# Edge-message selections split between VectorE and ScalarE in a graph layer on one core

## The edit

A selection was one VectorE instruction (equal, then times the weight). Now one VectorE tensor-tensor comparison writes four unweighted selections into a new buffer `pick`, 32 of them per chunk in place of 128 selections, and four ScalarE copies with a per-row scale turn them into `sel`. The window of destinations and weights (`win`) is copied in two halves of eight messages rather than at once. Buffers `Er` and `Rr` go from three slots to two, and `wAs` moves in memory.

```diff
-        Er = sb("Er", [P, P1, 2 * D], f32, c0)
-        Rr = sb("Rr", [P, P1, 2 * D], f32, c0)
+        Er = sb("Er", [P, 2, 2 * D], f32, c0)
+        Rr = sb("Rr", [P, 2, 2 * D], f32, c0)
...
+        pick = sb("pick", [P, U, P], f32, cm)
...
+            def weigh(turn, q):
+                after(act, "picked", 4 * turn + q)
+                for k in range(q * QU, (q + 1) * QU):
+                    A(sel[:, k, :], pick[:, k, :], ACT.Copy, scale=win[:, 0, k:k + 1]).then_inc(s["selections"], 1)
...
-            def turn_act(sort_turn, start, finish):
+            def turn_act(turn, sort_turn, start, finish, follow=True):
+                weigh(turn, 2)
                 if finish is not None:
                     mix_gelu(finish)
                 if sort_turn is not None:
-                    for j in range(BATCH[1][0], SORT):
+                    for j in range(*BATCH[1]):
+                        values(sort_turn, j)
+                weigh(turn, 3)
+                if sort_turn is not None:
+                    for j in range(*BATCH[2]):
                         values(sort_turn, j)
                 mix_sqrt(start, finish=finish is not None)
                 for j in range(*BATCH[0]):
                     if j == 4:
                         mix_norm(start)
+                        if follow:
+                            weigh(turn + 1, 0)
                     if sort_turn is not None:
                         values(sort_turn + 1, j)
                 mix_x1T(start)
+                if follow:
+                    weigh(turn + 1, 1)
...
-            def window(at):
-                v.tensor_copy(win[:, :, :], rec[:, :, ds(at * U, U)]).then_inc(s["window_ready"], 1)
+            def window(at, h):
+                v.tensor_copy(win[:, :, h * HU:(h + 1) * HU], rec[:, :, ds(at * U + h * HU, HU)]).then_inc(s["window_ready"], 1)
...
-            def select(k):
-                TS(sel[:, k, :], iota, win[:, 1, k:k + 1], win[:, 0, k:k + 1], ALU.is_equal, ALU.mult).then_inc(s["selections"], 1)
+            def select(turn, q):
+                after(dve, "window_ready", 2 * turn + q // 2)
+                after(dve, "message_product", turn * U + (q + 1) * QU - 1 - U)
+                TTo(pick[:, q * QU:(q + 1) * QU, :], iota.unsqueeze(1).broadcast_to([P, QU, P]),
+                    win[:, 1, q * QU:(q + 1) * QU].unsqueeze(2).broadcast_to([P, QU, P]), ALU.is_equal).then_inc(s["picked"], 1)
...
-                    if k < HU:
-                        select(k + HU)
+                    if k == 0:
+                        after(dve, "selections", (turn - 1) * U + U - 1)
+                        window(at, 1)
+                    if k in (1, 3):
+                        select(turn, 2 + k // 2)
...
-                        after(dve, "selections", turn * U + U - 1)
-                        window(then)
+                        after(dve, "selections", turn * U + HU - 1)
+                        window(then, 0)
...
-                    if follow is not None and k >= HU + 2:
-                        if k == HU + 2:
-                            after(dve, "window_ready", turn + 1)
-                            select(0)
-                            select(1)
-                        select(k - HU)
+                    if follow is not None and k in (HU + 2, HU + 5):
+                        select(turn + 1, 0 if k == HU + 2 else 1)
```

More of the change, by code:

```diff
@@ L104, in gps_layer @@
         qT = sb("qT", [P, P1, D], f32, c0)
+        wAs = sb("wAs", [P, 2, 4 * D], f32, c0)
         srci = sb("srci", [P, EC], i32, c0)
@@ L120, in gps_layer @@
         cm = ExitStack()
-        wAs = sb("wAs", [P, 2, 4 * D], f32, cm)
         wms = sb("wms", [P, 2, 2, D], f32, cm)
@@ L201, in gps_layer @@
         credit = {"elu_parts": 1, "kq_ready": P1, "q_transposed": P1, "qT_copied": 1, "pass1_stored": P1,
-                  "sort_product": SORT, "message_product": U, "message_added": 8, "mix_y_read": 1,
+                  "sort_product": SORT, "message_product": U, "selections": U, "message_added": 8, "mix_y_read": 1,
                   "mix_record_used": 1, "r_xT_copied": 2, "r_logits_product": 2, "r_logits": 2,
@@ L210, in gps_layer @@
                  "x_transposed xT_copied support_product support_copied kq_product v_product v_copied "
-                 "chunk_sorted records_ready window_ready indices_ready selections mix_record_in mix_product "
+                 "chunk_sorted records_ready window_ready indices_ready picked mix_record_in mix_product "
                  "mix_denominator mix_reciprocal mix_quotient mix_bn1 mix_bn2 mix_stats1 mix_deviations "
@@ L469, in elu_parts @@
                 after(act, "kq_product", t)
-                after(act, "kq_ready", t - P1)
-                A(Er[:, t % P1, :], bkq[:, :], ACT.Exp)
-                A(Rr[:, t % P1, :], bkq[:, :], ACT.Relu).then_inc(s["elu_parts"], 1)
+                after(act, "kq_ready", t - 2)
+                A(Er[:, t % 2, :], bkq[:, :], ACT.Exp)
+                A(Rr[:, t % 2, :], bkq[:, :], ACT.Relu).then_inc(s["elu_parts"], 1)
             def v_copy(t):
@@ L512, in _ @@
                 values(TL, j)
+            weigh(0, 0)
+            weigh(0, 1)
             def front_act(turn):
@@ L572, in turn_act @@
                 mix_x1T(start)
+                if follow:
+                    weigh(turn + 1, 1)
             act.wait_ge(s["columns_in"], 16)
-            turn_act(2 * TL - 1, 0, None)
+            turn_act(TL - 1, 2 * TL - 1, 0, None)
             with act.Fori(TL, (NCH - 1) * TL) as turn:
-                turn_act(turn + TL, turn - TL + 1, turn - TL)
-            with act.Fori((NCH - 1) * TL, NCH * TL) as turn:
-                turn_act(None, turn - TL + 1, turn - TL)
+                turn_act(turn, turn + TL, turn - TL + 1, turn - TL)
+            with act.Fori((NCH - 1) * TL, NCH * TL - 1) as turn:
+                turn_act(turn, None, turn - TL + 1, turn - TL)
+            turn = NCH * TL - 1
+            turn_act(turn, None, turn - TL + 1, turn - TL, follow=False)
             mix_gelu(TT - 1)
@@ L763, in kq_ @@
                 after(dve, "q_transposed", t - P1)
-                STT(kq[:, r, :], Er[:, r, :], 1.0, Rr[:, r, :], ALU.min, ALU.add).then_inc(s["kq_ready"], 1)
+                STT(kq[:, r, :], Er[:, t % 2, :], 1.0, Rr[:, t % 2, :], ALU.min, ALU.add).then_inc(s["kq_ready"], 1)
             def onehot(turn, b):
@@ L969, in _ @@
             dve.wait_ge(s["support_stored"], 1)
-            window(0)
+            window(0, 0)
             for q in range(4):
                 indices(0, q, 0)
-            after(dve, "window_ready", 0)
-            for k in range(HU):
-                select(k)
+            for q in range(2):
+                select(0, q)
             dve.load(regs[0:HU], btab[0:1, 0:HU])
```

## The program it belongs to

```python
xn = _layernorm(x)
support = xn @ gnn_weight                       # 3125 x 256
msgs = support[src] * edge_weight[:, None]      # 53125 x 256
x = x + segment_sum(msgs, dst, 3125) + gnn_b + mix(xn)   # mix: ELU attention, GELU MLP
x = x + moe(_layernorm(x))                      # top 2 of 16 experts, then layernorm
```

## Where the time went without the edit

| what | value |
|---|---|
| median of 3 runs | 1333.91 us |
| profiled execution: time, span | 1331.52 us, 1329.6 us |
| mean granted TensorE clock | 0.887 |
| busy: PE, PEld, DVE | 1023.2, 744.5, 861.8 us |
| busy: ACT, POOL | 562.5, 744.1 us |
| gathers (line 415, POOL) | 512, first and last start at 140.2 and 868.5 us |
| selections (line 833, DVE) | 512, 171.7 us busy, 356 ns mean |
| message additions (line 901, DVE) | 512, 212.5 us busy, 415 ns mean |
| sort comparisons (line 772, DVE) | 196, 147.8 us busy |

### Its profile

How to read it: one execution, slowest core, us unless ns; L and a number is a source line. 1 busy time by engine, 2 the same in 40 slices (tenths; PEclk the granted TensorE clock), 3 DMA queues, 4 the chain that set the end, 5 groups by cost and what they waited for, 6 DMA issues and landing times.

```text
span 1329.6 us, 20334 instructions
## 1 busy us (share of the span) xinstructions
PE 1023.2 (77%) x4350; PEld 744.5 (56%) x4351; DVE 861.8 (65%) x2560; ACT 562.5 (42%) x1517; POOL 744.1 (56%) x718
## 2 busy tenths in 40 slices
PE   0877589999898879887987687767269999999500
PEld 0555367777676657665765454447146666666300
DVE  7953668788889888798887766764822333232175
ACT  0755255555565455565653222222123333333273
POOL 0452637787677777777777777713224444444212
PEclk9999789999999899899998968855579999999955
DMA  5022213333633334644446545442045566665442
GB/s 193 17 95 83 68 48 105 116 94 107 114 109 106 98 102 128 139 141 124 149 122 151 150 130 150 109 110 79 1 147 189 190 192 190 185 189 162 136 148 76
DMA packets 97991, 164.32 MB, mean 124 GB/s; under 512 B 13939, under 2 KB 66269, under 8 KB 97810
## 3 DMA queue, kind: packets, MB, share of 16 engines
q0 software_dynamic: 30720, 83.93, 23.3%
q1 hardware_dynamic: 67218, 79.78, 18.3%
HBM read 138.96 MB, written 24.70 MB: 123 GB/s over the span
## 4 chain that ended last, share of the span: by engine, by line
PE 42%; DVE 15%; issue 13%; POOL 12%; DMA 10%; DVEq 3%; ACT 3%; SPq 1%; ACTq 0%; POOLq 0%
POOL g L415 11%; PE bank L1488 7%; PE bank L1333 7%; PE bank L1297 7%; DMA g<-support,idxw 7%; PE bank L1473 6%; DMA gx<-xn,gi 3%; PE bank L1273 3%; DVE xa L901 2%; PE bank L1267 2%; PE bank L1480 2%; PE bank L1434 1%; PE bank L1279 1%; DVE sel L833 1%; PE bank L1464 1%
## 5 line engine op out<-in xcount | busy, mean ns | idle before, releaser
L415 POOL DMA_INDIRECT g<-support,idxw x512 | 546.6, 1068 | 194.9 <-issue 142.8
L1333 PE MATMUL bank<-g,sel 128*128 128x256 f32 x1024 | 339.2, 429 | 97.6 <-DMA g<-support,idxw 73.4
L1333 PEld LDWEIGHTS bank<-g,sel 128*128 128x128 f32 x1024 | 190.1, 205 | 194.7 <-DMA g<-support,idxw 107.2
L901 DVE TENSOR_TENSOR xa<-xa,bank 128x256 f32 x512 | 212.5, 415 | 93.4 <-PE bank L1333 77.7
L1297 PE MATMUL bank<-OV,L 128*128 128x256 f32 x832 | 245.7, 396 | 30.0 <-ACT OV L491 19.3
L1297 PEld LDWEIGHTS bank<-OV,L 128*128 128x128 f32 x832 | 159.7, 197 | 67.8 <-ACT OV L491 31.3
L833 DVE TENSOR_SCALAR sel<-cs,win 128x128 f32<-128x128 f32 x512 | 171.7, 356 | 12.5 <-issue 12.2
L489 ACT ACTIVATE OV<-O,wt 128x128 f32<-128x128 f32 x421 | 159.6, 390 | 24.4 <-DVE O L772 24.3
L429 POOL DMA_INDIRECT y_rows<-yo,si x64 | 63.2, 987 | 139.0 <-DVE gi L1157 103.5
L491 ACT ACTIVATE OV<-O,eid 128x128 f32<-128x128 f32 x357 | 139.0, 389 | 0.0
L614 ACT ACTIVATE hT<-bank,b1s 128x128 f32<-128x128 f32 x256 | 73.0, 368 | 121.9 <-PE bank L1480 121.9
(11 more groups left out here) (234 smaller groups left out, 1337.7 us busy)
## 6 DMA issues: line engine op xcount, KB each, us to landing
w2s<-in_w SPq DMA_DIRECT2D x64, 512.0 KB, 3.8
g<-support,idxw POOLq DMA_INDIRECT x512, 2.9
w1s<-in_w SPq DMA_DIRECT2D x16, 512.0 KB, 4.2
mr<-mixrec SPq DMA_DIRECT2D x25, 256.0 KB
w1s<-y_rows SPq DMA_DIRECT2D x4, 1280.0 KB, 10.9
mixrec<-qT SPq DMA_DIRECT2D x25, 128.0 KB, 1.8
xn<-u SPq DMA_DIRECT2D x5, 640.0 KB, 3.3
mixrec<-xr SPq DMA_DIRECT2D x12, 256.0 KB, 2.5
```

What stands on the lines that cost most here:

```text
L415: pool.indirect_dma_start(out=g[:, j, :], out_offset=None, in_=support[:, :], in_offset=bass.IndirectOffsetOnAxis(ap=idxw[:, j:j + 1], axi ...
L901: TTo(xt(b), xt(b), region(turn, k), ALU.add).then_inc(s["message_added"], 1)
L1333: mm(region(turn, k), sel[:, k, :], g[:, k, :], start=True, stop=True).then_inc(s["message_product"], 1)
```

## Expected

The prediction took GpSimd's gathers to set the pace: 1334 us, plus 27 for comparisons holding gathers, minus 10 for shorter index waits, gave 1351, taken as 1349 because comparisons stand singly; range 1328 to 1364 us.

## Timing with the edit

Run time went up by 3.8%.

| what | before | after |
|---|---|---|
| median | 1334.95 us (4 runs) | 1386.53 us (4 runs, 1384.66 to 1389.0) |
| ratio, 95% interval | | 1.0384 (1.0348 to 1.0419) |
| profiled execution: time, span | 1331.52, 1329.6 us | 1384.66, 1382.8 us |
| busy DVE, ACT, POOL | 861.8, 562.5, 744.1 us | 815.7, 711.6, 757.2 us |
| granted TensorE clock | 0.887 | 0.871 |

What follows compares the result with a forecast made beforehand.

Steps and rivals of the forecast that it cites:

- the main term: On the gathers' path: 128 new VectorE comparisons at 0.21 us each add 27 us.
- The step that GpSimd sets the pace between 550 and 700 us, with only 2.7 us of its idle time spent waiting for VectorE: Between 550 and 700 us gathers are busy 116.5 us, idle 34.4 us, mostly a fixed 0.30 us ahead of each.
- The step that a lighter VectorE returns some 10 us of the waits for indices: Over 665 us of messages, less VectorE work returns most index waits, 2.7 us in 150, some 10 us.
- The step that ScalarE takes on 16 copies of 0.39 us a turn and has room for them, entered in the sum as nothing: ScalarE takes 6.2 us more per 21 us turn and has room, though its waits for the mixer may hold some.
- The step that each of the 128 comparisons holds gathers by 0.21 us, 27 us: Gathers lost 9.2 us to 44 comparisons between 550 and 700 us, 0.21 us each; 128 new ones add 27 us.
- The forecast took 2 us off for this: New comparisons stand singly, not in pairs, so the forecast was taken as 1349 us in place of 1351.
- mean of 0.92 us for gathers beside selections: In the last chunk, 41 gathers took 37.82 us with selections and no comparisons, so selections cost gathers nothing.
- The way to the other side, ending at about 1327 us: Single comparisons miss gather starts, losing a few us; shorter index waits bring 10 us; faster by over 0.3% given 0.17.

## Afterwards

### Why the prediction missed

The forecast was 1349 us, in a range of 1328 to 1364; 1386.53 us were measured. The direction was right, the size was three and a half times too small, and the main term was the wrong one: the sum put ScalarE's waits for VectorE at nothing, and they, with the copies behind them, are what costs.

**Main cause.** ScalarE works in order, and the change puts weightings ahead of work that TensorE and VectorE wait for, each group behind a wait for a VectorE comparison that comes late. Behind that wait stand the copies, then the GELU's table load and the GELU, or the sort's values, or the ELU parts and copies of the projections. TensorE or VectorE stops for them, VectorE then frees the index columns late, and GpSimd, which sets the pace, stands still. Its waits for indices went from 52.0 to 97.4 us, 45.4 of the 53.0 us by which the last gather is later. 25.0 of the 45.4 us lie in the first eight turns, which have no GELU; there VectorE waited for ScalarE's ELU parts, 48.7 us where it was 27.0. In the later turns it is the GELU and the sort's values: in one place ScalarE waited 8.41 us for a comparison and TensorE 6.17 us for the GELU behind it. Two runs show it from both sides. With the same work, but the weightings for messages 8 to 15 moved further back in ScalarE's order (behind the GELU and the sort's values, and behind ELU parts in the first turns), the changed kernel took 1345.7 us: about 40 us back. With only the waits and as many copies added to the kernel before, in the places of the change and without its comparisons, it took 1378.3 us, 44.5 us more.

**The step that GpSimd sets the pace between 550 and 700 us, with only 2.7 us of its idle time spent waiting for VectorE.** Right for that stretch and that kernel: there the gathers and their 0.30 us filled 151 of 150 us. It was carried over to all the messages, which the forecast put at 665 us; from the first gather to the last it is 728 us, and the waits for indices are 52.0 us, 41.1 of them in the first eight turns. In the first eight turns the loss is 24.6 us and at turns 14 and 15 it is 15.5 us, and neither lay in the stretch that the rows were taken from.

**The step that a lighter VectorE returns some 10 us of the waits for indices.** This step failed too. The waits grew by 45.4 us. VectorE was 46 us less busy, but its work now had ScalarE in series: an index column becomes free when the message that used it is multiplied, and that now needed a ScalarE weighting, or stood in TensorE's queue behind a GELU.

**The step that ScalarE takes on 16 copies of 0.39 us a turn and has room for them, entered in the sum as nothing.** This is the step that failed most: right as a count of copies, wrong in leaving out the wait ahead of each group. The copies alone, with no wait for VectorE, cost 2 to 3 us (ratio 1.0019, interval 1.0003 to 1.0036), so there was room. The waits alone cost 11 us (1.0081). Both together cost 44.5 us (1.0337). What a busy share can't say is what stands ahead of what. The trace of before had the evidence: ScalarE waited for TensorE ahead of each GELU, 58.7 us in 25 waits, so it came to the GELU early, and TensorE waited for the GELU for 0.7 us in all. A wait put in front of it uses up that lead first and is then paid by TensorE: with the waits alone 5.9 us of the lead are left and TensorE waits 25.0 us.

**The step that each of the 128 comparisons holds gathers by 0.21 us, 27 us.** The mechanism holds, the term was mis-sized. In the last chunk, where no sort comparisons run, 128 gathers take 124.6 to 125.1 us in the changed kernel, in it with the weightings moved back, and with the comparisons added to the kernel before, against 121.7 to 122.6 us without: 0.08 us for each, some 10 us for 128 if the other chunks are alike. The 0.21 us had been worked out from comparisons that run in pairs of 1.3 to 1.6 us, longer than the 1.25 us from one gather to the next, so that some gather's start always falls into them. Of 32 single ones of 0.68 us, added to the kernel before in its last chunk, only 7 had over 0.2 us left to run when a gather started, and those gathers took 1.36 us; where the comparison ended within 0.15 us of the start the gather took 0.95. The forecast took 2 us off for this; it should have more than halved the term. (Its mean of 0.92 us for gathers beside selections came from a stretch whose ends cut gathers; over the last chunk it is 122.08 us for 128, 0.954 us, and the conclusion that selections cost gathers nothing stands.) The Trainium skill, "SBUF — State Buffer", section "Who interferes with whom", says that a VectorE instruction with two SBUF inputs contends with a GpSimd instruction that reads SBUF. The trace agrees as far as it goes: the gather whose start such a comparison covered took 1.54 us in place of 0.95. Which part of the chip the two share, no run here shows.

**The way to the other side, ending at about 1327 us.** Its first half came true, as most single comparisons missed the starts of gathers. It also needed the waits for indices to shrink. No run came under the time of before; the nearest, with the copies alone, took 1335.0 us.

**What stays open.** Why waits and copies compound to 3.4 times their sum was not taken apart by a run. The traces suggest a reason for the turns with a GELU: of ScalarE's lead of 58.7 us ahead of it the waits alone leave 5.9 us and the copies alone 9.1 us, so either takes nearly all of it and both together find none left. TensorE's waits for the GELU are 0.7 us with the copies alone, 25.0 us with the waits alone and 51.6 us with both. And after a stop of 6.17 us TensorE ran 5 us at half clock. How much of the 44.5 us is the clock was not measured. Of the changed kernel's last 11 to 14 us, with the weightings moved back, about 10 us are the size of the holding by comparisons, but its gathers' total in the whole span (554.9 us, 8.3 over before) is no proof: the kernel with copies alone had 554.9 us as well, without a comparison. Only the last chunk separates them. The halved window copies and the two slots of Er and Rr were not tried alone. The kernel with copies alone had the two slots, and copies and slots together cost 2 to 3 us; the kernel with waits alone had three slots. No trace of a kernel with two slots lists a wait of ScalarE for a freed slot of Er or Rr, so they are an unlikely part of the compounding. In the changed kernel VectorE waited 1.7 us for ScalarE ahead of the window copies.

### What to carry to other kernels

When work moves to an engine "with room", look up what that engine does next after each insertion point and who waits for it: an engine that runs its instructions in the order written and blocks on a late producer passes the whole wait on to every consumer behind it. Here the same instructions cost 52 us ahead of the GELU and the ELU parts, and 11 to 14 us with half of the groups moved behind them. An engine that waits a lot for others (58.7 us ahead of the GELU) is not idle capacity to be filled with new waits, it is lead time, and the better place for the new work, in this kernel, was behind what the critical consumers read. And take the rows for a sum from every kind of turn, since 24.6 us of this loss came in turns 0 to 7 and 15.5 us in turns 14 and 15, which the chosen stretch doesn't contain.

### What the runs showed of the hardware

- A 0.68 us VectorE comparison with both inputs in SBUF held an indirect gather that started beside it: 1.53 us where both began together, 0.95 us where the comparison ended within 0.15 us of the gather's start. Over a chunk that is 0.08 us for each single comparison, against 0.21 us in the sort's pairs if all that gathers took above 0.95 us between 550 and 700 us is put down to them.
- After 6.17 us without a matmul, and 1.3 us of matmuls, the granted clock was 0.50 (1.2 GHz) over 5 us in which TensorE had no pause; two 128x256 matmuls then took 1.06 us in place of 0.59.
